# Binary convolution and gated state-space block: the channel gate of three strips of an image goes from ScalarE and VectorE to VectorE alone

## The diff under test

For strips 7, 8 and 9 of the images 0 to 13, VectorE gates the first channel half too, just ahead of the second, and ScalarE's `apply_gate` is left out. The waits for `gated` are left out for these strips, and its counts are made smaller by the strips that ScalarE no longer gates.

```diff
--- before.py
+++ after.py
@@ -329,6 +329,15 @@
 
             return i < NB - 2 and 2 <= c < 10
 
+        def whole(i, c):
+
+            return i < NB - 2 and 7 <= c < 10
+
+        def scalar_gated(i, c):
+
+            full = min(i, NB - 2)
+            return i * NP - 3 * full + c + 1 - (min(max(c - 6, 0), 3) if i < NB - 2 else 0)
+
         def halves_done(i, c):
 
             return 8 * i + c - 1
@@ -936,7 +945,7 @@
                             square(i, NU - 1, 1, first)
                             if more and channels:
                                 average(i - 1, 9)
-                        if at := strip_at(i, h, 3):
+                        if (at := strip_at(i, h, 3)) and not whole(*at):
                             apply_gate(*at)
                         if h == 1 and channels:
                             gate_exp(i - 1)
@@ -1196,11 +1205,14 @@
                     if c == 2:
                         dve.wait_ge(st_steps, (i + 1) * ST_STEPS)
                     dve.wait_ge(g_in[b], 16 * ring_turns(i, c))
+                    if whole(i, c):
+                        nc.vector.tensor_scalar(xg[b][:, 0, :], xg[b][:, 0, :], gate_scale(i, 0), gbias[:, i % 2, 0:1], ALU.mult, ALU.add)
                     nc.vector.tensor_scalar(xg[b][:, 1, :], xg[b][:, 1, :], gate_scale(i, 1), gbias[:, i % 2, 1:2], ALU.mult, ALU.add
                                             ).then_inc(gated_1, 1)
 
                 def max_halves(i, c):
-                    dve.wait_ge(gated, i * NP + c + 1)
+                    if not whole(i, c):
+                        dve.wait_ge(gated, scalar_gated(i, c))
                     if halved(i, c):
                         dve.wait_ge(gated_1, halves_done(i, c))
                     if c >= 2:
@@ -1365,7 +1377,8 @@
 
                 def channel_sums(i, c):
 
-                    pe.wait_ge(gated, i * NP + c + 1)
+                    if not whole(i, c):
+                        pe.wait_ge(gated, scalar_gated(i, c))
                     if halved(i, c):
                         pe.wait_ge(gated_1, halves_done(i, c))
                     for j in range(NJ):
```

## The computation

```python
# layer 0: group norm, sign, depthwise 3x3 convolution with signed weights, residual
x = x + depthwise3x3(sign(_gn(x)), sign(kernel))
# layer 1
v = _gn(x)
avg, mx = mean(v, (1, 2)), max(v, (1, 2))
ca_gate = sigmoid(fc(avg) + fc(mx))          # one number per image and channel
xc = v * ca_gate                             # the channel gate
m = mean(xc, channels)                       # per pixel
mxc = max(xc, channels)                      # per pixel
y = state_space_scan(m)                      # 16 states, along the pixels of an image
s = conv7x7([m, mxc])
x2 = xc * sigmoid(y) + xc * sigmoid(s)
out = relu((x2 - mean(x2)) * rsqrt(var(x2) + EPS) * bn_gamma + bn_beta)
x = x + out
```

## The kernel as it stood

| | before |
|---|---|
| median time | 3324.34 us |
| the profiled execution's own time | 3321.06 us |
| its span | 3319.3 us |
| busy over the span: PE, DVE, ACT | 2550.5, 2975.9, 2700.6 us |
| span from 400 to 1600 us: PE, DVE, ACT busy | 1137.84, 1087.06, 1030.43 us |
| granted clock from 400 to 1600 us | 1.00 |
| DVE waits at L1209 (maximum) for ACT L882 (gate), 400 to 1600 us | 46.4 us in 36 waits |

### One profiled run, no edit

How to read it: one execution, slowest core, us unless ns; L and a number is a source line. 1 busy time by engine, 2 the same in 40 slices (tenths; PEclk the granted TensorE clock), 3 DMA queues, 4 the chain that set the end, 5 groups by cost and what they waited for, 6 DMA issues and landing times. The chain is left out here.

```text
span 3319.3 us, 50742 instructions
## 1 busy us (share of the span) xinstructions
PE 2550.5 (77%) x17105; PEld 1634.9 (49%) x17105; DVE 2975.9 (90%) x4060; ACT 2700.6 (81%) x3772; POOL 56.9 (2%) x111
## 2 busy tenths in 40 slices
PE   7899999999999999999987333333576777767766
PEld 5566666666566666666442000000355555555555
DVE  8788998899988999889976899999999999999998
ACT  6788888888888888888774687888788888888888
POOL 3000000000000000000001200000000000000000
PEclk9999999999999999999998555555778777777788
DMA  8899999999999999999856699999699999999997
GB/s 318 321 373 401 380 368 361 366 399 373 363 359 369 403 382 365 363 366 389 281 166 167 273 420 420 420 419 396 248 428 429 429 429 420 419 421 423 423 420 327
DMA packets 199057, 1227.97 MB, mean 370 GB/s; under 512 B 29793, under 2 KB 38937, under 8 KB 157645
## 3 DMA queue, kind: packets, MB, share of 16 engines
q1 hardware_dynamic: 195884, 1223.41, 92.0%
q0 software_dynamic: 2976, 2.00, 0.3%
HBM read 805.14 MB, written 420.17 MB: 369 GB/s over the span
## 5 line engine op out<-in xcount | busy, mean ns | idle before, releaser
L1440 PE MATMUL psum<-signs,taps 128*128 128x448 f16 x4032 | 857.7, 356 | 25.9 <-DVE signs L1071 14.0
L1554 PE MATMUL psum<-signs,picked 12*128 12x448 bf16 x896 | 327.2, 508 | 340.9 <-DMA signs<-gate_scratch 268.9
L1440 PEld LDWEIGHTS psum<-signs,taps 128*128 128x128 f16 x4032 | 387.8, 98 | 349.4 <-issue 36.4
L1945 ACT ACTIVATE stage<-psum 128x512 f32<-128x512 f32 x784 | 406.4, 613 | 163.7 <-DMA out_dram<-stage 143.4
L1965 DVE SCALAR_TENSOR_TENSOR xc<-xt,curs,psum 128x1792 f32<-128x1792 f32 x222 | 452.0, 2077 | 76.5 <-PE psum L1554 73.1
L835 ACT ACTIVATE xt<-psum 128x896 f32<-128x896 f32 x416 | 378.3, 911 | 153.4 <-PE psum L1338 129.3
L1757 DVE SCALAR_TENSOR_TENSOR xc<-xt,curs,psum 128x1792 f32<-128x1792 f32 x224 | 455.6, 2077 | 33.9 <-PE psum L1554 33.1
L1691 ACT ACTIVATE xc<-xc 128x1792 f32<-128x1792 f32 x224 | 380.1, 1697 | 95.5 <-DVE xc L1757 95.5
L1122 DVE CUSTOM_DVE_ANT_0 xt<-scratch,xt 128x896 f32<-128x896 int8 x416 | 435.7, 1084 | 14.5 <-ACT scratch L843 14.5
L1338 PE MATMUL psum<-ident,stage 128*128 128x128 f32 x3066 | 409.3, 275 | 18.4 <-DMA stage<-x_dram 10.6
L1933 ACT ACTIVATE xc<-xc,bn,curs 128x1792 f32<-128x1792 f32 x224 | 411.4, 1901 | 7.6 <-DVE xc L1965 4.2
(11 more groups left out here) (222 smaller groups left out, 2816.1 us busy)
## 6 DMA issues: line engine op xcount, KB each, us to landing
xt<-x_scratch SPq DMA_DIRECT2D x210, 1792.0 KB
out_dram<-stage SPq DMA_DIRECT2D x112, 1792.0 KB, 13.5
stage<-x_dram SPq DMA_DIRECT2D x219, 896.0 KB, 8.9
xc<-x_scratch SPq DMA_DIRECT2D x210, 896.0 KB, 8.1
x_scratch<-xt SPq DMA_DIRECT2D x208, 896.0 KB, 8.3
x_scratch<-last_unit SPq DMA_DIRECT2D x16, 896.0 KB, 9.1
signs<-ssm_scratch SPq DMA_DIRECT2D x14, 448.0 KB, 4.8
xc<-ssm_scratch SPq DMA_DIRECT2D x14, 448.0 KB, 5.1
```

Source lines behind the costliest of these rows:

```text
L1440: return nc.tensor.matmul(turn[h % 2][:, b * 512:b * 512 + HB], taps[:, j, t, :], signs[:, j, r:r + RT // 2, dw:dw + W], start=t == 0, sto ...
L1554: last = nc.tensor.matmul(dst[:, b, :], picked[:, b * P:(b + 1) * P], gate_rows[:, s * BW:(s + 1) * BW], start=True, stop=True)
L1945: nc.scalar.activation(outs[n % 2][:, 2 * k:2 * k + 2, :].rearrange("p t c -> p (t c)"), out_ps[k % 4], ACT.Identity).then_inc(staged, 1)
```

## Expected

The prediction took TensorE as the limit of the stage where the change acts. With a gain of 0 us and a loss of 0 us on the path, it forecast 3323 us, between 3313 and 3331.

## Timing with the edit

The edit hardly moved the run time (+0.31%).

| | before | after |
|---|---|---|
| median time, 23 runs each | 3327.27 us | 3336.25 us (3328.52 to 3354.98) |
| ratio to before, 95% interval | | 1.0031 (1.0019 to 1.0043) |
| span of the profiled execution | 3319.3 us | 3341.4 us |
| last stage, from VectorE's first copy to the end | 976.8 us | 990.4 us |

The kernel became slower by 9 us by the medians and 10.3 us by the ratio. The two profiled executions lie 22 us apart, more than that, so their difference has to be split by place before it is explained. First the page after: the span, the busy times, and the queue that carries instructions. Before, the page had 80 packets (0.65 MB) on that queue.

A forecast was written before the change was run, and what follows sets the result against it.

The forecast's parts named there:

- TensorE bounds the first stage and did not wait for the gate of strips 7 and 8: Stage of the change: TensorE busy 1137.84 of 1200 us; its channel sums follow the convolution matmuls with no idle time.
- VectorE's added 0.74 us fits into its old wait: Strips 7 and 8: VectorE waited 1.08 us for ScalarE's gate; with both halves its maximum starts 0.4 us sooner.
- At strip 9 the gate only filled a gap: Image end: ScalarE's next evacuation waits for TensorE's transposes (0.20 us idle), so removing the gate leaves the gap.
- The moved work is worth 0 us: 42 gates: ScalarE loses 47 us of work, which turns into idle time; VectorE gains 31 us; the path stays the same.
- So the gain on the path is 0 us, the loss 0 us: Sum over strips 7, 8 and 9 of 14 images: moving the gates neither shortens nor lengthens the path.
- The way to a slower kernel that I named: Each image's end: VectorE's second gate delays additions and the sign chain TensorE waits for; 14 x 0.74 = 10 us, 3335 us.
- The slower outcome: Whole kernel slower by over 0.3%; chance 0.05, against 0.87 for within 0.3% and 0.08 for faster.

## Afterwards

### Why the prediction was right where the gates are, and wrong in the result

The main cause: taking 42 instructions out of ScalarE's stream moved the loop of the last stage, which follows further on in that stream, to a place where each iteration fetches its code again. Queue 14, which carries code, had no packet between 2600 and 3200 us before and 25 after, an iteration of two images grew from 122.1 to 124.0 us, and the last stage from 976.8 to 990.4 us. With the gates left on VectorE and 42 empty instructions put back on ScalarE, the ratio to the kernel before was 1.000 (0.9988 to 1.0012). With no gate moved and 214 empty instructions ahead of ScalarE's work, which put the loop 256 instructions behind its bad place, the packets came back (23 in the same 600 us), an iteration took 124.4 us and the kernel 3338.52 us. With no gate moved and VectorE's code moved by 42 instead, it took 3322.22 us (ratio 0.9996, 0.998 to 1.0011). The clock does not explain it either: from 2600 to 3200 us the granted clock was 0.78 before and 0.76 after, but 0.79 in the kernel before with 86 empty instructions on ScalarE, whose iterations took 124.0 us all the same.

- **TensorE bounds the first stage and did not wait for the gate of strips 7 and 8: right.** After the change its channel sums still start at the end of the convolution matmuls (828.86 us), without idle time, and from 400 to 1600 us no wait of TensorE is put down to a gate, before or after.
- **VectorE's added 0.74 us fits into its old wait: right.** The maximum comes 0.40 us sooner after the first gate (1.43 instead of 1.83 us), and 46.4 us of waits for ScalarE's gate from 400 to 1600 us have shrunk to 2.0 us.
- **At strip 9 the gate only filled a gap: right.** ScalarE's idle time before the next evacuation grew from 0.20 to 1.23 us, ended by the same transposes.
- **The moved work is worth 0 us: right.** From the first image's sum of x to the last, the first stage took 1524.8 us before and 1526.8 us after; with the gates moved and ScalarE's code put back it took 1524.2 us, and the whole kernel the time before, within 0.12%.
- **"So the gain on the path is 0 us, the loss 0 us": here the prediction failed.** The sum had the durations of the moved gates and nothing for their number. 42 instructions fewer on ScalarE is a change of its own, in a stage where no line was edited. That term was missing; it measured 6 x 1.9 = 11.5 us between the two traces. The last stage took 976.8 us before, 979.5 us in the changed kernel with 42 or with 8 empty instructions on ScalarE, and 978.5 us with VectorE's code moved alone; it took 990.4 us in the changed kernel, and 990.1 us in the kernel before with ScalarE's code moved by 214 or by 86. The two groups lie 11.6 us apart in the mean. The measured ratio of 1.0031 is 10.3 us. Some 3 us of the 13 us between the forecast of 3323 us and the measured 3336.25 us are no part of this: the kernel before stood at 3324.34 us over the three runs that the forecast started from, and at 3327.27 us over 23.
- **The way to a slower kernel that I named (VectorE's second gate delays its additions at the end of an image, 3335 us) is not what happened,** though its time lies within 2 us of the measured 3336.25 us. It would have made the first stage 10 us longer; it became 2.0 us longer, one image alone having taken 4.0 us more at a granted clock of 0.96 against 1.00, and with ScalarE's code put back it was 0.6 us shorter than before. A number that fits does not show its mechanism.
- **The chances.** The slower outcome had 0.05. The warning was in reach: the kernel ends in a loop on ScalarE, and the diff changes the count of that engine's instructions ahead of it.

How an iteration loses only 1.9 us though ScalarE stands still for 8.0 us in it (40.0 us over five iterations): before, ScalarE had idle time in this stage, 101.6 us in 600 us of waiting for the output transfers. After, that wait was 65.3 us. The stage goes by its transfers (the DMA share was 1.01 before and 0.99 after), and my reading is that most of a halt comes out of waits that were there anyway.

Why the loop is bad at position 2908 of ScalarE's stream and not at 2916 (eight empty instructions added to the changed kernel) or 2950 (the kernel before): the fetched packets hold 8 KB, and the effect returned after a shift of 128 instructions, so I take 128 instructions to be one packet. The loop's 261 instructions lie in three such blocks, except where they start in the last four places of a block; then they touch a fourth. The five packets of an iteration fit this: four blocks and the one after them. This is a reading of five positions, 2908, 3036 and 3164 bad (the last two are the kernel before with 86 and 214 empty instructions), 2916 and 2950 good, and is not shown: the edges of the blocks were not located, so no run shows that the loop touches three blocks at one place and four at the other.

The Trainium skill, page "Runtime: NRT & Kernel Launch", section "Instruction fetch mechanics", says that most engines hold 32 KiB of instructions (512), that fetching ahead is sequential, and that a taken branch to code no longer held waits for a DMA. The traces agree with the wait at the jump back: at each of the five loop heads after the change ScalarE stood still for 5.0 to 5.2 and then 2.9 to 3.0 us, with packets of code inside these halts. That the same 261 instructions stay held at another place because they then lie in fewer blocks is my reading above. The page also states blocks of 16 KiB (256 instructions); on queue 14 the packets had 8 KB and the effect came back after 128, and the measurement decides. Another instruction queue of the same run, queue 8, did have packets of 16 KB (117 packets, 1.92 MB).

What is not explained: 7 us of the 22 us between the two profiled executions arose in the scan at about 1800 us, where the granted clock was 0.52 against 1.00, and 3.3 us by the end of the first stage, where one image took 4.0 us longer at a granted clock of 0.96 against 1.00. Neither is needed for the medians. Over 1760 to 1840 us the clock was 0.76 before, 0.69 after, 0.71 with the gates on VectorE and ScalarE's code moved back, a kernel that was not slower at all, and 0.77 with 214 empty instructions, one that was. What decides the clock there was not tried.

### What to carry to other kernels

Before costing a change, count the instructions that it adds to or takes from each engine ahead of that engine's loops; for the loop of 261 instructions here, a shift of eight decided whether every iteration fetched its code. Other lengths were not tried. The sign in a profile is idle time put down to "issue" at the head of each iteration, together with packets of an instruction queue where there were none. A few empty instructions at a place where the engine is idle then tell a real effect of the edit from one of its place, and eight of them brought this kernel back to the time before (ratio 0.9978, 0.9949 to 1.0007).

### What the hardware showed that I had not expected

- Equal work at another place of the code made the kernel slower: 3335.1 us, in a single execution, with ScalarE's code moved by 86 instructions and 3338.52 us by 214, against 3327 to 3329 us. Of the latter, the empty instructions themselves took 5.0 us.
- Its edge is sharp: with ScalarE's loop eight instructions further on, the packets fell from 25 to 1 in 600 us.
- Halts of 8.0 us of one engine in each iteration cost 1.9 us, in a stage whose DMA share was 1.01 without them.
